# Attention stores the normed rows in transposed form, and one batch's up steps stand before the experts

### Which function is being tuned?

```python
x = x + attention(layernorm(x))                 # 8 x 512 x 256
n = layernorm(x)
shared = (silu(n @ Wg.T) * (n @ Wu.T)) @ Wd.T   # 256 -> 704 -> 256
shared = shared * sigmoid(n @ ws.T)
rw, sel = top_k(softmax(n @ gate.T), 2)         # 16 experts
rw = rw / rw.sum()
expert_out = sum of rw * expert[sel](n)         # 256 -> 2*128 -> 256
out = x + expert_out + shared
```

### What does the change do?

Attention also stores `x2T`, the normed rows transposed (which it made for the gate's logits), and the shared network of batches 0 to 7 loads that form and splits it from SBUF; the transposes "fT" and those of `transpose_xn` are left out. The load of batch 1's rows moves from the end of the attention block to its last turn. In the feed-forward block up(4) and its activations stand before the experts, and only down(4) behind them; the split of batch 5's rows runs in the experts' last slots. The splitting of the experts' weights is spread over batches 1 to 4, the additions of gathered rows over batches 4 to 7 with fewer in batch 4. The routing tiles `both`, `earlier` and `ones` lie in the space of `rows_held`, and the expert pairs' `hT_hi` and `hT_lo` in space of their own, since `h_hi` and `h_lo` hold batch 4 during the experts. The same in code:

```diff
@@ attention, SyncE
             if it == B - 1:
                 shared_weights(0)
                 shared_weights(1)
-                sp.wait_ge(xn2_out, 16)
-                sp.dma_start(xn_f, xn2_v[0]).then_inc(first_in, 16)
+                sp.wait_ge(x2T_out, 16)
+                sp.dma_start(xf, x2T_v[0]).then_inc(first_in, 16)
...
             if it == B:
                 shared_weights(4)
                 shared_weights(5)
+                sp.wait_ge(first_in, 16)
+                sp.wait_ge(freed["dve"], plan.freed("fT", DK - 1)[1])
+                sp.dma_start(xf, x2T_v[1]).then_inc(first_in, 16)
...
             if before:
+                sp.wait_ge(freed["act"], plan.freed("x2T", (it - 1, DK - 1))[1])
+                sp.dma_start(x2T_v[it - 1], x2T[:, :, :]).then_inc(x2T_out, 16)
                 sp.wait_ge(freed["dve"], plan.freed("O", (it - 1, 1))[1])
                 sp.dma_start(x1_v[it - 1], x1[:, :, :]).then_inc(x1_out, 16)
...
+        sp.wait_ge(x2T_out, 16 * B)
         sp.wait_ge(zero_rows_out, 16 * ZERO_DMAS)
-        sp.wait_ge(first_in, 16)
-        sp.wait_ge(work_ready, plan.upto("ready", "fT", DK - 1))
-        sp.dma_start(xn_f, xn2_v[1]).then_inc(first_in, 16)
         sp.wait_ge(first_in, 32)
@@ attention, ScalarE
             elif kind == "x2T":
+                if which[0]:
+                    act.wait_ge(x2T_out, 16 * which[0])
@@ feed-forward, constants
-EXPERTS_FROM = [0, 0, 6, 11, 16]
+EXPERTS_FROM = [0, 0, 4, 8, 12, 16]
-TILES_BESIDE = {4: (0, 1, 1, 1, 1, 1, 2), 5: (1, 1, 1, 1, 1, 1, 1), 6: (1, 1, 1, 1, 1, 1, 1), 7: (1, 1, 1, 1, 1, 1, 1)}
+TILES_BESIDE = {4: (0, 0, 0, 0, 0, 0, 1), 5: (1, 1, 1, 2, 1, 1, 2), 6: (1, 1, 2, 1, 1, 2, 1), 7: (1, 1, 2, 1, 2, 1, 1)}
@@ feed-forward, ScalarE
         def split_xT(b, ks=range(DK)):
+            if b >= 2:
+                act.wait_ge(xn_in, 16 * (b - 1))
+            act.wait_ge(up_ready, (b - 1) * FT)
             for k in ks:
-                act.wait_ge(xT_ready, (b - 1) * DK + (k + 1))
-                act.activation(xT_hi[:, k, :], ps[:, k, :], ACT.Copy).then_inc(xT_hi_done, 1)
+                if b == FIRST + 1:
+                    act.wait_ge(m_up, TILE_PAIRS - DK + k + 1)
+                act.activation(xT_hi[:, k, :], xn[:, k, :], ACT.Copy).then_inc(xT_hi_done, 1)
@@ feed-forward, VectorE
+            if b == FIRST:
+                add_shared(b)
+                for j in range(FT + 1):
+                    beside(b, j)
+                return
+            products(b, beside)
+            if b < B - 1:
+                split_xT(b + 1)
+            beside(b, FT)
+            add_shared(b)
+            if b == FIRST - 1:
+                products(FIRST, beside)
...
         def tiles():
+            dve.wait_ge(h_split, FIRST * FT)
             for q in range(2):
                 lower_x(q)
             slots_of_loop(slot)
@@ feed-forward, TensorE
         def shared(b, more):
-            if b:
+            if b not in (0, FIRST):
                 up(b)
-            if b and more:
-                transpose_xn(b + 1)
             down(b)
+            if b == FIRST - 1:
+                up(FIRST)
...
         def tiles():
-            pe.wait_ge(xT_split, (FIRST - 1) * DK)
+            pe.wait_ge(xT_split, FIRST * DK)
             for q in range(2):
                 transpose_x(q)
-            pe.wait_ge(h_done, (FIRST - 1) * FT)
+            pe.wait_ge(h_done, FIRST * FT)
```

More of the change, by code:

```diff
@@ L99, in banks_of @@
         return 2 if which < FT - 1 else int(which == FT - 1)
+    if kind == "fT":
+        return 0
     return {"S": HALVES, "PV": 1}.get(kind, kind in EMPTIED_BY)
@@ L113, in __init__ @@
         self.banked_place = {step: n for n, step in enumerate(self.banked)}
-        self.totals = {"ready": self.sums(lambda kind: kind in EMPTIED_BY), "hi": self.sums(lambda kind: kind in SPLIT_STEPS)}
+        self.totals = {"ready": self.sums(lambda kind: kind in EMPTIED_BY and kind != "fT"), "hi": self.sums(lambda kind: kind in SPLIT_STEPS)}
         for engine in ("act", "dve"):
@@ L222, in build_attention @@
     xf_hi, silu, h, h_hi, h_lo = shared_views(stacks, rows_held, heads_held)
-    up_parts, down_parts, stage, xn_f, _ = ffn_views(stacks, projected, w_lo)
+    up_parts, down_parts, stage, xf, _ = ffn_views(stacks, projected, w_lo)
     chunks = []
@@ L270, in build_attention @@
     emptied = {**freed, "exp": exp_done, "copy": o_copied, "up": h_made}
-    x1_out, xn2_out = sem("x1_out"), sem("xn2_out")
+    x1_out, xn2_out, x2T_out = sem("x1_out"), sem("xn2_out"), sem("x2T_out")
     shared_in, shared_hi, shared_lo = [sem("shared_in0"), sem("shared_in1")], sem("shared_hi"), sem("shared_lo")
@@ L278, in build_attention @@
     xn2_v = xn2_dram.rearrange("(b t p) d -> b p t d", b=B, p=P)
+    x2T_v = x2T_dram.rearrange("b p (k t) -> b p k t", k=DK)
     plan = Schedule()
@@ L533, in step @@
         def step(kind, which):
-            if kind in EMPTIED_BY and kind not in ("max", "oT", "O", "L"):
+            if kind in EMPTIED_BY and kind not in ("max", "oT", "O", "L", "fT"):
                 act.wait_ge(work_ready, plan.upto("ready", kind, which))
@@ L540, in step @@
             elif kind == "fT":
-                act.activation(xf_hi[:, which, :], bank, ACT.Copy).then_inc(hi_done, 1)
+                act.wait_ge(first_in, 16)
+                act.activation(xf_hi[:, which, :], xf[:, which, :], ACT.Copy).then_inc(hi_done, 1)
             elif kind == "U":
@@ L631, in step @@
             elif kind == "fT":
-                lower(kind, which, xf_hi[:, which, :], xT_lo[:, which, :])
+                dve.wait_ge(hi_done, plan.upto("hi", kind, which))
+                dve.tensor_tensor(out=xT_lo[:, which, :], in0=xf[:, which, :], in1=xf_hi[:, which, :].bitcast(f32), op=ALU.subtract)\
+                   .then_inc(freed["dve"], 1)
             elif kind == "U":
@@ L818, in step @@
                 transposed(kind, which, xn)
[L819 to L824, removed]
             elif kind == "U":
@@ L931, in ffn_views @@
     return ((up_hi, up_lo), (down_hi, down_lo), stage.rearrange("p (two n) -> p two n", two=2),
-            rows.rearrange("p (t d) -> p t d", t=TB), others.rearrange("p (t d) -> p t d", t=TB))
+            rows.rearrange("p (k t) -> p k t", k=DK), others.rearrange("p (t d) -> p t d", t=TB))
 def shared_views(stacks, rows_held, heads_held):
@@ L973, in build_ffn @@
     args, exps, slot_f = (places[n].rearrange("p (c t) -> p c t", c=2) for n in ("args", "exps", "slot_f"))
-    earlier, ones = sb("earlier", [P, P], bf16), sb("ones", [P, P], bf16)
-    both, tiles_i = sb("both", [P, NT, E], bf16), sb("tiles_i", [P, E], mybir.dt.int32)
+    routed_by = rows_held[:, 0].bitcast(bf16)
+    both = routed_by[:, 0:NT * E].rearrange("p (t e) -> p t e", t=NT)
+    earlier, ones = (routed_by[:, NT * E + n * P:NT * E + (n + 1) * P] for n in range(2))
+    tiles_i = sb("tiles_i", [P, E], mybir.dt.int32)
     xT_hi, silu, h, h_hi, h_lo = shared_views(stacks, rows_held, heads_held)
@@ L979, in build_ffn @@
     xgT_hi, xgT_lo = xT_hi, xT_lo
-    hT_hi, hT_lo = (v[:, 0:2, 0:2 * P] for v in (h_hi, h_lo))
+    hT_hi, hT_lo = w_lo[:, 3], sb("hT_lo", [P, 2, 2 * P], f32r)
     silu_e, h_e = (v[:, :, 0:2 * F].rearrange("p two (t f) -> p two t f", t=2) for v in (silu, h))
@@ L1055, in load_xn @@
         def load_xn(b):
-            sp.dma_start(xn[:, :, :], item(xn2_v, b)).then_inc(xn_in, 16)
+            sp.dma_start(xn[:, :, :], item(x2T_v, b)).then_inc(xn_in, 16)
         def load_x1(b):
@@ L1060, in load_x1, with load_next_xn @@
             sp.dma_start(x1[:, :, :], item(x1_v, b)).then_inc(x1_in, 16)
-        def load_next_xn(b, more):
-            if b and more:
-                sp.wait_ge(xT_ready, DK * b)
+        def load_next_xn(b):
+            if b not in (0, FIRST, B - 1):
+                sp.wait_ge(xT_split, DK * b)
                 load_xn(b + 1)
@@ L1072, in first_half @@
         def first_half(b, more):
-            load_next_xn(b, more)
+            load_next_xn(b)
             if b == 0:
@@ L1101, in tiles @@
                 load_pair(q)
-            sp.wait_ge(xT_ready, DK * (FIRST - 1))
-            load_xn(FIRST)
+            sp.wait_ge(xT_split, DK * FIRST)
+            load_xn(FIRST + 1)
             slots_of_loop(slot)
@@ L1182, in split_xT, with shared, activations @@
         def split_xT(b, ks=range(DK)):
+            if b >= 2:
+                act.wait_ge(xn_in, 16 * (b - 1))
+            act.wait_ge(up_ready, (b - 1) * FT)
             for k in ks:
-                act.wait_ge(xT_ready, (b - 1) * DK + (k + 1))
-                act.activation(xT_hi[:, k, :], ps[:, k, :], ACT.Copy).then_inc(xT_hi_done, 1)
-        def shared(b, more, beside=None):
-            if b == 0:
-                return
+                if b == FIRST + 1:
+                    act.wait_ge(m_up, TILE_PAIRS - DK + k + 1)
+                act.activation(xT_hi[:, k, :], xn[:, k, :], ACT.Copy).then_inc(xT_hi_done, 1)
```

(36 more changed lines are left out.)

12 lines of the change are left out of this document (6 added, 6 removed).

### What does the profiler show before the change?

One profiled execution on the slowest core, in us unless ns is written; L12 is line 12 of the kernel. 1 busy time (PEld: TensorE's weight loads), 2 busy tenths in 40 slices (PEclk: granted clock), 3 DMA queues, 4 the chain that ended last, 5 costly groups with the idle time before them and its releaser, 6 DMA issues. The chain is left out here.

```text
span 785.6 us, 16690 instructions
## 1 busy us (share of the span) xinstructions
PE 706.8 (90%) x5970; PEld 561.8 (72%) x5970; DVE 528.1 (67%) x1158; ACT 400.7 (51%) x779; POOL 327.3 (42%) x678
## 2 busy tenths in 40 slices
PE   1579999999999999999998687999499999899997
PEld 1446576676766767676665576888499999788886
DVE  6286788887888888787843677556155555367567
ACT  3116756666675657657665324334166666433222
POOL 5203527274452725625382227777200000177770
PEclk9888999999999999999999979999699999999999
DMA  5578657577774758747331297654555565378763
GB/s 155 197 265 280 232 191 251 184 257 251 265 254 163 270 182 296 243 176 250 98 101 60 80 344 271 203 199 153 183 168 189 190 185 175 134 217 270 248 187 120
DMA packets 102319, 159.84 MB, mean 203 GB/s; under 512 B 7520, under 2 KB 78176, under 8 KB 98016
## 3 DMA queue, kind: packets, MB, share of 16 engines
q1 hardware_dynamic: 96096, 141.99, 53.7%
q0 software_dynamic: 6144, 16.79, 6.6%
HBM read 86.66 MB, written 71.83 MB: 202 GB/s over the span
## 5 line engine op out<-in xcount | busy, mean ns | idle before, releaser
L657 DVE TENSOR_REDUCE neg_max<-ps_w 128x1 f32<-128x512 f32 (+3 forms) x352 | 202.7, 633 | 46.1 <-PE ps_w L762 46.0
L578 ACT ACTIVATE probs<-ps_w 128x512 f32<-128x512 f32 x320 | 165.4, 621 | 10.1 <-PE ps_w L778 10.0
L415 POOL TENSOR_TENSOR pool_scratch<-minus_half 1x1 f32<-1x1 f32 x190 | 34.8, 183 | 244.1 <-ACT probs L578 201.8
L1177 POOL DMA_INDIRECT ex<-yg_dram,slots x64 | 64.2, 1003 | 147.1 <-DMA yg_dram<-y 127.9
L447 POOL TENSOR_SCALAR_AFFINE_SELECT probs<-probs 128x256 f32<-128x256 f32 (+1 forms) x224 | 93.8, 430 | 0.0
L1165 POOL DMA_INDIRECT xg_dram<-srow,slots x64 | 67.5, 1055 | 33.8 <-issue 18.9
L1196 ACT ACTIVATE rows_held<-ps_f 128x512 f32<-128x512 f32 (+1 forms) x42 | 25.0, 596 | 107.8 <-PE ps_f L188 107.8
L789 PE MATMUL ps_w<-probs,v_aug 128*32 128x512 f32 (+3 forms) x1024 | 78.9, 450 | 0.9 <-DVE x_lower L621 0.6
L186 PE MATMUL ps_f<-stacks 128*128 128x512 f32 x154 | 61.5, 399 | 4.9 <-DVE rows_held L1383 4.9
L789 PEld LDWEIGHTS ps_w<-probs,v_aug 128*32 128x32 f32 x1024 | 31.4, 112 | 43.1 <-issue 34.1
L188 PE MATMUL ps_f<-stacks 128*128 128x512 f32 x154 | 60.7, 394 | 0.0
(11 more groups left out here) (191 smaller groups left out, 1788.3 us busy)
## 6 DMA issues: line engine op xcount, KB each, us to landing
qk_dram<-projected SPq DMA_DIRECT2D x96, 256.0 KB, 5.7
stacks<-qk_dram SPq DMA_DIRECT2D x16, 1024.0 KB, 7.2
heads_held<-qk_dram SPq DMA_DIRECT2D x12, 1024.0 KB, 6.3
xg_dram<-zeros SPq DMA_DIRECT2D x20, 512.0 KB, 10.4
srow<-xg_dram SPq DMA_DIRECT2D x40, 256.0 KB, 2.9
ex<-experts SPq DMA_DIRECT2D x4, 1536.0 KB, 14.7
yg_dram<-projected SPq DMA_DIRECT2D x20, 256.0 KB, 2.1
yg_dram<-y SPq DMA_DIRECT2D x20, 256.0 KB, 2.2
```

What stands on the lines that cost most here:

```text
L415: ticks = Ticks(pool, pool_ticks, lambda: pool.tensor_tensor(out=pool_scratch[:, 0:1], in0=minus_half[0:1, 0:1], in1=minus_half[0:1, 0:1], ...
L578: act.activation(probs[:, g, p * PAIR + half * BANK:p * PAIR + (half + 1) * BANK], ps_w[:, plan.bank(kind, which, half), :], ACT.Exp).then ...
L657: dve.tensor_reduce(out=neg_max[u][:, qt, first:first + len(heads)], in_=bank[:, 0:len(heads) * width].rearrange("p (h n) -> p h n", h=len ...
L1177: pool.indirect_dma_start(out=back[:, m, c, :], out_offset=None, in_=yg_rows, in_offset=bass.IndirectOffsetOnAxis(ap=slots[:, c, m:m + 1], ...
```

### How long did it take before?

| what | value |
|---|---|
| time, median of 3 | 786.67 us |
| the profiled execution, its time | 787.38 us |
| the profiled execution, its span | 785.6 us |
| mean granted TensorE clock | 0.965 |
| granted clock from 557 to 562 us, and from 562 to 567 us | 0.50, 0.60 |
| TensorE busy | 706.8 us (90%), 5970 matmuls |
| VectorE busy | 528.1 us (67%) |
| ScalarE busy | 400.7 us (51%) |
| GpSimd busy | 327.3 us (42%) |
| DMA | 159.84 MB, mean 203 GB/s |

### What was predicted before the run?

The prediction took GpSimd's gathers to set the end: last rows land near 769 us, additions and gated sum take 4 to 5, the store 2.6, giving a span of 777 us and a time of 778 us, range 775 to 782.5.

### Did it help?

Change in run time: -1.3%.

The kernel after took 776.54 us (median of 4 runs, 775.4 to 778.12), the kernel before 786.77 us in the same comparison: a ratio of 0.9874, 95% interval 0.9854 to 0.9895, or 10.2 us less. The profiled execution took 777.0 us, its span is 775.2 us (785.6 before).

What follows compares the result with a forecast made beforehand.

Steps and rivals of the forecast that it cites:

- The gathers set the end: End of the kernel: GpSimd's 64 gathers, one behind another from 683.4 to 765.9 us, now set the end; last rows land near 769.
- The block opens about 2 us sooner: Border of attention and the next block: with the last load moved ahead, the block opens about 2 us sooner than 452.62.
- The low-clock start at the experts should go: Behind the wait for scattered rows: the clock of 0.50 and 0.60 in 557 to 567 us goes, giving back some 2.5 us.
- The experts start near 565 us and end near 679: Expert stage: start near 565 us, some 2.5 us later than before (562.5), and end near 679, as before.
- the 16.17 us of up steps: Fifth batch's up steps, moved ahead of the experts: with 3 us of transposes gone, TensorE could end 19 us sooner.
- The extra stores fit beside the others: Attention turns: an added store of 0.5 MB per turn was expected to fit beside the other transfers.
- The way to a slower kernel: Attention: the extra store delays loads by over 1 us in each of 8 turns, GpSimd starts later; 789 us, slower chance 0.06.

### Why was the prediction right, and where its steps were off?

The total was right: 778 us with a range of 775 to 782.5 was forecast, 776.5 us was measured (786.8 before). It was right in part by errors that cancelled. The main causes of the 10.2 us are two. The second block of the program opens 4.8 us sooner (447.8 instead of 452.6 us; profiles of the same code up to there open at 445.9 to 449.4). And the end is no longer set by TensorE and VectorE but by GpSimd's gathers, so that the stretch from the first gather to the end shrank from 102.2 to 92.7 us; 3.9 us were given back between the two, from the opening to the first gather.

- **The gathers set the end: right.** The prediction said that the last gathered rows would land near 769 us and that 7 to 8 us would follow. They landed at 768.8, and 6.4 us followed. The sum's own figures give 769.9 for the landing (765.9 + 4.0); the last gather landed 2.7 us behind its start and not 4.0, the median. TensorE ended its last product 18.9 us sooner (761.9 instead of 780.8), where 19 was forecast, and most of that was hidden behind the gathers. With 8 more transposes in each of the last three batches the stretch from the first gather to the end stayed the same (92.6 against 92.7 us), and with half of the gathers left out the kernel took 769.3 us. In every profile with all 64 gathers they run one behind another, 82.0 to 83.8 us from the first start to the last, whatever was changed on TensorE. The Trainium skill's page "GPSIMD Engine Reference", section "When to use GPSIMD", says that GpSimd is the only choice for gather and scatter with indices from the data; the trace agrees, as all 64 gathers and all 64 scatters of the kernel after run on it.
- **The block opens about 2 us sooner: mis-sized, 4.8 us.** The early load is worth what was said: alone in the kernel before it brought 2.2 us, and put back in the kernel after it cost 2.1. Left out was attention's last turn. The 8 transposes of batch 0's rows in it had no term in the sum; putting them back made the block open 2.7 us later (450.5 us) and the kernel 4.2 us slower by the timed runs (781.1 us). Their own 1.15 us are less than half of the 2.7: TensorE waited 0.6 us more until VectorE had freed their bank, and behind that its granted clock was 0.68 instead of 1.00, so that 32 matmuls took 3.98 us instead of 2.36. That last part is partly chance: the clock fell there in all three profiled kernels that have the transposes, and in two of the eleven that don't.
- **The low-clock start at the experts should go: wrong.** The prediction took the long wait for the scattered rows (11.45 us) as the cause and thought that filling it with the up steps would do. A new wait of 3.0 us came up in its place, since VectorE has to finish the last product of the up steps before it splits the experts' first rows, and the clock fell as low (0.50 from 560 to 565 us): the experts took 117.1 us, as before (117.3). With that wait filled by transposes nobody reads, the clock stayed at 1.00 and the experts took 114.7 us; the timed gain, 776.3 us against 776.5, is not resolved. The Trainium skill's page "TensorE: Matmul & The Clock Gate" tells, in its section "HAM oscillation — how this bites in real kernels", of waits for transfers that bring the clock down again and again; here the wait was one of 3.0 us for VectorE, and the clock came down behind it to 0.50.
- **The experts start near 565 us and end near 679: right at the end, by two errors.** They started at 561.3, for the greater part since the block opened 2.8 us sooner than reckoned, and the last result left TensorE's bank at 679.0 (678.4 and 0.6 us), since the low clock had stayed. That the two cancelled is luck.
- **What carries the gain: the balance was misread.** The prediction put the 16.17 us of up steps first. With them back behind the experts, and with them the spread of the weights' splits and of the additions, the time was 777.9 us and the span 775.5 (after: 776.5 and 775.2). Ahead of the experts they make TensorE the limit of a stretch in which it used to wait, and hold the gathers up by up to 3.6 us; behind the experts the gathers let only 4.4 us of their absence through. The rest of the change, the transposed rows and the early load, carries nearly all of the gain without them, 8.7 us by the ratio: 2.2 us are the load, 2.7 (by the opening) to 4.2 (by the timed runs) the transposes left out of attention's last turn, and about 2.4 the 24 left out behind the experts, when TensorE still sets the end there (an estimate: 32 of them put back made the stretch 3.2 us longer). In the kernel after those last ones show no worth, since the gathers have taken the end over.
- **The extra stores fit beside the others: right.** The way to a slower kernel was that each of 8 stores of 0.5 MB delays a turn by over 1 us. Storing the transposed rows twice gave 777.2 us, the same within the intervals, and only 0.7 us at the opening. That a second store is nearly free is shown; that the first one is too is argued from it.

What stays open: how much the up steps' place is worth (0.3 us by the spans, 1.3 by the ratios, within the noise), and how much of the earlier opening is the clock's chance. The stretch from the first gather to the end differs by 1.7 us between two profiles of the same code there, 102.2 us in the kernel before and 100.5 in the kernel before with only the early load, through a wait for a load by tokens (1.2 and 0.5 us) and a lower clock from 680 to 684 us (0.74 and 1.00); so of the 9.5 us by which it is shorter in the kernel after, up to 1.7 may be chance. No run put that load by tokens back alone.

### What carries over to other kernels?

Work moved into a wait pays only what the next limit lets through, at both ends: ask when the engine that is filled up becomes the limit ahead of the move, and which engine takes the end over behind it. Here 16 us of moved matmuls brought 0.3 to 1.3 us, which the noise covers, and a load issued some instructions sooner brought 2. Price a wait by what the clock does behind it too: a filling of matmuls that nobody reads, in two waits of TensorE, together with a better order of the last additions, took another 5 us off, to 771.2 us. And before a lower clock in one profile is put down to a change, look for it in the profiles of the kernels without the change.

### What did the runs show of the hardware?

Not expected: behind a wait of 3.0 us TensorE's granted clock was as low (0.50 from 560 to 565 us) as behind one of 11.45 us (0.50 from 557 to 562 us and 0.60 from 562 to 567 us before the change). Four waits of 0.41 to 0.63 us one after another, with 8 transposes ahead of them, were followed by 0.50 over 3 us in all three profiles that have them. Three waits of 0.57, 0.48 and 0.48 us, without the fourth, were followed by 1.00 in nine profiles, and in two of the same code by 0.50 to 0.52 (32 matmuls took 2.36 us in the nine, 3.23 and 4.49 us in the two). With 16 transposes issued right after the block had opened the clock stood at 1.00 from 452 to 457 us, and at 0.50 without them, in one profile each.

A transfer that is issued last in the first block of this program holds up all engines: the second block opened 6.6 to 6.7 us behind attention's last transposes with the early load (7.3 with the second store), 8.7 and 9.4 us with the late one.
